# Where the T sums, the residual and the first sub-tile's columns stand in a hand-ordered transformer layer on eight cores

## The chip, the cores and the metric

The kernel runs on the 8 cores of one Trainium2 chip. Each core computes 16 of the 128 graphs alone; nothing is exchanged. The time is device microseconds of the slowest core: 300.01 us, the median of 3 runs (299.95 to 319.79).

## The reference

One layer of a graph transformer over x of shape (128, 64, 512), with a boolean 64 x 64 mask for each graph, 8 heads of 64, and a hidden width of 2048:

```python
nx = _layernorm(x, ln1_g, ln1_b)
q = (nx @ Wq + bq).reshape(B, S, HEADS, HEAD_DIM)
k = (nx @ Wk + bk).reshape(B, S, HEADS, HEAD_DIM)
v = (nx @ Wv + bv).reshape(B, S, HEADS, HEAD_DIM)
scores = jnp.einsum('bqhd,bkhd->bhqk', q, k) / np.sqrt(HEAD_DIM)
scores = jnp.where(adj_mask[:, None, :, :], scores, NEG)
attn = jax.nn.softmax(scores, axis=-1)
out = jnp.einsum('bhqk,bkhd->bqhd', attn, v).reshape(B, S, H)
x = x + (out @ Wo + bo)
nx = _layernorm(x, ln2_g, ln2_b)
mlp = jax.nn.gelu(nx @ W1 + b1, approximate=False) @ W2 + b2
return x + mlp
```

All of it is float32.

## The kernel before

A core's 1024 tokens are 8 sub-tiles of 128 rows (two graphs each), in two tiles of four. Every float32 product is made of three products of rounded parts: an operand is split into hi (rounded, ScalarE, `ACT.Copy` into float32r) and lo (the difference, on GpSimd for weights and on VectorE for activations), and hi*lo + hi*hi + lo*hi are summed in PSUM. Here PE is TensorE, ACT ScalarE, DVE VectorE, POOL GpSimd, SP SyncE.

Five engines run five lists of steps, all written out by hand; each step waits for counting semaphores and each engine works through its list strictly in order. So the order of the calls in the source is the order of the work, and a step that waits holds everything behind it on its engine. SP issues all loads in a fixed order: x of sub-tiles 0 and 1, four chunks of Wv, x of 2 and 3, then Wq, Wk and the rest.

The V stage (the first 26 us). For sub-tile m DVE makes the row statistics (`row_stats`, L870, and `mean_and_variance`, L875 and L877), POOL the power -1/2 (`norm_power`, L465), DVE z (`normalise`, L884). PE turns z (`turn`, L1227: four transposes), and the columns are scaled by the layer norm's weights: for sub-tile 0 on DVE (`full_zT0`, L893), for the others on ACT (`full_zT`, L609). Then zT_hi (`hi_zT`, L618, ACT) and zT_lo (`lo_zT`, L899, DVE). `first_v(t)` makes V of sub-tile t from 12 products of 128x512 (L1214), in three passes over four chunks; it may put a turn in front of its k-th product. The parts of Wv come from `cut_hi` (L596, ACT) and `cut_lo` (L471 on POOL, L904 on DVE for chunk 3). Warm-up products of the identity matrix (L1392) fill PE before that. Then come the four Q and four K units (`unit`, L1155 to L1157).

The middle (134 to 175 us). W1's product is done with one level of a Strassen-Winograd scheme: the activation halves B11, B12, B21, B22 are combined into T1 to T4 by `right_sum(m)` on DVE, four 128x256 additions or subtractions in SBUF for each of the sub-tiles m = 12 to 15 (L968, L969, L971, L973); POOL makes the like sums of the weights (`sums`, L490) and their lo parts (`left_lo`, L513). `right_hi` (ACT, L703) and `right_lo` (DVE, L979) split T2, T3, T4. At the same time tile 1's attention ends: `attend(7)` on PE, `lo_o(7)` on DVE (L937: oT_lo), `project_out(7)` on PE (L1155 to L1157), `residual(n)` on DVE (L946: adds the projection to the rows and frees its bank, for which the hidden product two steps later waits), then the second layer norm. `down(r)` multiplies the r-th piece of the hidden layer by W2: four sub-tiles of three products each. It needs h_hi and h_lo (`cut_h`: L956 and L960 on DVE; for r >= 8 the rounding is ACT's L688), and the h parts have two buffers. DVE's list between the two, before the change, reads:

```python
normalise(2 * SUBS - 2)
lo_o(SUBS - 1)
right_sum(SUBS + SL + 1)
cut_h(0)
residual(SUBS - 1)
```

SUBS is 8, SL 4, KC 4.

## Time and profile before

| | |
|---|---|
| median of 3 runs | 300.01 us (299.95 to 319.79) |
| the profiled execution, its own time | 299.98 us |
| span of its slowest core | 298.3 us (all cores 293.1 to 298.3) |
| PE busy | 286.0 us (96%) |
| DVE, ACT, POOL busy | 176.7 (59%), 142.5 (48%), 157.2 us (53%) |
| chain that ended last | PE 80%, DVE 5%, issue 5%, ACT 4%, DMA 3%, POOL 2% |

The span is from the first to the last instruction of a core; the time of an execution also has what lies around it. "Busy" of PE counts modelled ends of pipelined products, so the starts of products tell the pace better. In a timeline a row shows start, duration, engine, line and operation, and in brackets how long the engine had idled before it and what ended that. A row with x4 is four instructions, and its duration the sum of theirs.

### The profile page before, as it was taken

The page shows a single profiled execution, that of the slowest core. Times are in us where ns is not written, and L with a number is a line of the kernel's source. Part 1 is how long each engine was busy: PE and PEld are TensorE (multiplying, and loading weights), DVE is VectorE, ACT ScalarE, POOL GpSimd, SP SyncE. Part 2 cuts the span into 40 slices and gives each one's busy share as a digit, 9 for nine tenths or more (in the row PEclk, how much of TensorE's full clock was granted, in tenths as well). Part 3 has the DMA queues.
Part 4 walks back from the last instruction along what each step waited for, and adds up shares of the span by engine and source line. Part 5 has one row for each costly group of instructions (what it writes and reads, how often), then busy time and mean ns, then how long its engine had stood idle before and what let it go on. Part 6 is the DMA issues. An engine that isn't in the chain of part 4 may idle for free.

```text
span 298.3 us, 5329 instructions; the slowest of 8 cores (293.1 to 298.3 us)
## 1 busy us (share of the span) xinstructions
PE 286.0 (96%) x1741; PEld 231.3 (78%) x1741; DVE 176.7 (59%) x271; ACT 142.5 (48%) x274; POOL 157.2 (53%) x128
## 2 busy tenths in 40 slices
PE   6889999999999999996989999999999999999995
PEld 5668888777877877875767888888888888888884
DVE  3758631676584657669899974575844645232233
ACT  2567379332475556567755336623435443333230
POOL 1525973890044007976740586998989996000000
PEclk9999999999999999999999999999999999999999
DMA  5998100004004000160298002131364300000003
GB/s 133 316 298 246 51 0 3 0 2 143 0 3 144 0 2 0 36 212 3 95 227 242 1 0 61 48 102 40 79 205 142 143 0 0 2 1 0 0 0 141
DMA packets 16298, 23.29 MB, mean 78 GB/s; under 512 B 1416, under 2 KB 8720, under 8 KB 16272
## 3 DMA queue, kind: packets, MB, share of 16 engines
q1 hardware_dynamic: 16256, 22.96, 25.6%
q8 instruction: 14, 0.23, 0.3%
q14 instruction: 12, 0.10, 0.1%
q10 hardware_dynamic: 16, 0.00, 0.0%
HBM read 20.86 MB, written 2.10 MB: 77 GB/s over the span
## 4 chain that ended last, share of the span: by engine, by line
PE 80%; DVE 5%; issue 5%; ACT 4%; DMA 3%; POOL 2%; SPq 0%; DVEq 0%; ACTq 0%; POOLq 0%
PE ps_unit L1155 12%; PE ps_unit L1157 11%; PE ps_unit L1156 11%; PE ps_o L1157 5%; PE ps_o L1155 5%; PE ps_o L1156 5%; PE ps_pair L1155 5%; PE ps_pair L1157 4%; PE ps_pair L1156 4%; PE ps_unit L1214 3%; PE ps_pT L1155 2%; PE ps_pT L1157 2%; PE ps_pT L1156 2%; ACT zT_full L609 2%; DMA left_raw<-W 1%
## 5 line engine op out<-in xcount | busy, mean ns | idle before, releaser
L471 POOL TENSOR_TENSOR w_lo<-w_raw,w_hi 128x512 fp32r<-128x512 f32 x24 | 33.4, 1411 | 16.9 <-ACT w_hi L596 16.9
L490 POOL TENSOR_TENSOR left_raw<-left_raw,left_raw 128x512 f32<-128x512 f32 x24 | 35.0, 1466 | 13.8 <-DVE T_lo L979 10.2
L960 DVE TENSOR_TENSOR h_lo<-h,h_hi 128x512 fp32r<-128x512 f32 x24 | 23.5, 980 | 21.5 <-ACT h_hi L688 20.6
L513 POOL TENSOR_TENSOR left_part<-left_raw,left_part 128x512 fp32r<-128x512 f32 x20 | 28.5, 1448 | 7.1 <-ACT left_part L695 7.1
L465 POOL TENSOR_TENSOR rstd<-var_eps,neg_half 128x1 f32<-128x1 f32 x16 | 9.5, 598 | 37.5 <-DVE var_eps L877 37.5
L1157 PE MATMUL ps_o<-w_hi,h_lo 128*128 128x512 f32 x64 | 24.9, 389 | 0.0
L1155 PE MATMUL ps_o<-w_lo,h_hi 128*128 128x512 f32 x64 | 24.9, 389 | 0.0
L1156 PE MATMUL ps_o<-w_hi,h_hi 128*128 128x512 f32 x64 | 24.9, 389 | 0.0
L676 ACT ACTIVATE h<-h,cols_sb 128x512 f32<-128x512 f32 x16 | 11.5, 716 | 23.6 <-DVE h L994 23.6
L688 ACT ACTIVATE h_hi<-h 128x512 fp32r<-128x512 f32 x16 | 10.1, 632 | 24.8 <-PE ps_o L1157 23.7
L695 ACT ACTIVATE left_part<-left_raw 128x512 fp32r<-128x512 f32 x20 | 11.6, 621 | 19.5 <-POOL left_raw L490 19.5
L960 DVE TENSOR_TENSOR h_lo<-snap,h_hi 128x512 fp32r<-128x512 f32 x8 | 5.9, 742 | 17.1 <-ACT h_hi L688 17.1
L609 ACT ACTIVATE yT_full<-ps_zT,cols_sb 128x128 f32<-128x128 f32 x32 | 12.0, 460 | 7.5 <-PE ps_zT L1227 7.5
L899 DVE TENSOR_TENSOR zT_lo<-zT_full,zT_hi 128x512 fp32r<-128x512 f32 x8 | 5.5, 691 | 15.8 <-ACT zT_hi L618 15.8
L1155 PE MATMUL ps_unit<-yT_lo,w_hi 128*128 128x512 f32 x28 | 11.9, 424 | 2.7 <-DVE rows L946 2.7
L1155 PE MATMUL ps_pair<-w_lo,h_hi 128*128 128x512 f32 x32 | 12.8, 399 | 1.7 <-DVE h_lo L960 1.5
L870 DVE BATCH_NORM_STATS2 stats<-rows 128x6 f32<-128x512 f32 x16 | 11.1, 692 | 5.4 <-DMA rows<-x 4.6
L1157 PEld LDWEIGHTS ps_o<-w_hi,h_lo 128*128 128x128 f32 x64 | 12.0, 188 | 2.5
L1156 PEld LDWEIGHTS ps_o<-w_hi,h_hi 128*128 128x128 f32 x64 | 12.0, 188 | 2.5
L1155 PEld LDWEIGHTS ps_o<-w_lo,h_hi 128*128 128x128 f32 x64 | 12.0, 188 | 2.5
L596 ACT ACTIVATE w_hi<-w_raw 128x512 fp32r<-128x512 f32 x24 | 13.8, 623 | 0.0
L884 DVE TENSOR_SCALAR z<-rows,moments,rstd 128x512 f32<-128x512 f32 x12 | 10.8, 901 | 4.8 <-POOL rstd L465 4.8
(186 smaller groups left out, 831.6 us busy)
## 6 DMA issues: line engine op xcount, KB each, us to landing
left_raw<-W SPq DMA_DIRECT2D x28, 256.0 KB, 4.3
w_raw<-W SPq DMA_DIRECT2D x16, 256.0 KB, 7.0
rows<-x SPq DMA_DIRECT2D x8, 256.0 KB, 8.9
w_raw<-W SPq DMA_DIRECT2D x2, 1024.0 KB, 6.3
out<-rows SPq DMA_DIRECT2D x8, 256.0 KB, 2.2
wv_raw<-Wv SPq DMA_DIRECT2D x4, 256.0 KB, 7.0
wq_raw<-Wq SPq DMA_DIRECT2D x4, 256.0 KB, 8.6
wk_raw<-Wk SPq DMA_DIRECT2D x4, 256.0 KB, 9.1
```

Source lines behind the costliest of these rows:

```text
L471: pool.tensor_tensor(lo, raw, hi.bitcast(FP32), ALU.subtract).then_inc(w_ready_pool, 1)
L490: pool.tensor_tensor(out[:, :, :], a[:, :, :], b[:, :, :], sign).then_inc(left_sums, 1)
L513: pool.tensor_tensor(lo[:, :, :], raw[:, :, :], hi[:, :, :].bitcast(FP32), ALU.subtract)\
L596: act.activation(hi, raw, ACT.Copy).then_inc(w_hi_ready, 1)
L609: act.activation(full[:, c, :], turned(m)[:, c, :], ACT.Identity, bias=beta_col[:, c:c + 1], scale=g_col[:, c:c + 1]).then_inc(zT_full_rea ...
L676: ins = act.activation(h_rows(r), h_rows(r), ACT.Gelu, bias=b1_col[:, c:c + 1])
L695: act.activation(hi[:, :, :], raw[:, :, :], ACT.Copy).then_inc(left_hi_ready, 1)
L870: dve.bn_stats(stats[:, m, :], rows[:, m % SUBS, :]).then_inc(stats_ready, 1)
L960: dve.tensor_tensor(h_lo[:, q % 2, :], h_rows(q), h_hi[:, q % 2, :].bitcast(FP32), ALU.subtract)\
L1155: pe.matmul(ps, lhs_hi, rhs_lo, start=start, stop=False, skip_group_check=adds_on)
L1156: pe.matmul(ps, lhs_hi, rhs_hi, start=False, stop=False, skip_group_check=adds_on)
L1157: return pe.matmul(ps, lhs_lo, rhs_hi, start=False, stop=stop, skip_group_check=adds_on)
```

## The change

In front, DVE makes the first sub-tile's columns before z of sub-tile 1, wv_lo of chunk 3 before the mean of sub-tile 2, and zT_lo(1) before z of sub-tile 3. PE's turn of sub-tile t + 1 stands inside `first_v(t)` behind one or two products (before, the turn of t + 2 stood there, deeper in, and turn 1 ahead of all); seven warm-up products stand where three and two stood. POOL makes its third wv_lo before the power of sub-tile 2, and ACT moves the columns of sub-tile 3 behind V of sub-tile 1 and the first wq_hi.

In the middle, `right_sum(12)` stands behind residual(6) and its statistics, `right_sum(13)` behind the lo part of h(2), the other two follow one lo part later, `lo_o(7)` stands in front of z of sub-tile 6, and the rounding of h(2) to h(7) moves from DVE to ACT.

PE in the V stage, from the turn of sub-tile 0 on (ps_zT and ps_pT are the turns' banks, ps_unit0 and 1 those of V; wv_hi_43 and wv_lo_44 the parts of Wv), before:

```order
L1227 MATMUL ps_zT<-ident,z_68 128x128 x4
L1392 MATMUL ps_unit0<-ident 128x128 x3
L1227 MATMUL ps_pT<-ident,z_68 128x128 x4
L1392 MATMUL ps_unit0<-ident 128x128 x2
L1214 MATMUL ps_unit0<-wv_hi_43,zT0_hi_55 128x512 x4
L1214 MATMUL ps_unit0<-wv_hi_43,zT0_lo_57 128x512 x4
L1214 MATMUL ps_unit0<-wv_lo_44,zT0_hi_55 128x512 x2
L1227 MATMUL ps_zT<-ident,z_68 128x128 x4
L1214 MATMUL ps_unit0<-wv_lo_44,zT0_hi_55 128x512 x2
L1214 MATMUL ps_unit1<-wv_hi_43,zT0_hi_55 128x512 x4
```

and now:

```order
L1235 MATMUL ps_zT<-ident,z_68 128x128 x4
L1400 MATMUL ps_unit0<-ident 128x128 x7
L1222 MATMUL ps_unit0<-wv_hi_43,zT0_hi_55 128x512
L1235 MATMUL ps_pT<-ident,z_68 128x128 x4
L1222 MATMUL ps_unit0<-wv_hi_43,zT0_hi_55 128x512 x3
L1222 MATMUL ps_unit0<-wv_hi_43,zT0_lo_57 128x512 x4
L1222 MATMUL ps_unit0<-wv_lo_44,zT0_hi_55 128x512 x4
L1222 MATMUL ps_unit1<-wv_hi_43,zT0_hi_55 128x512 x2
L1235 MATMUL ps_zT<-ident,z_68 128x128 x4
L1222 MATMUL ps_unit1<-wv_hi_43,zT0_hi_55 128x512 x2
L1222 MATMUL ps_unit1<-wv_lo_44,zT0_hi_55 128x512 x4
```

The turn of sub-tile 1 (ps_pT) stands behind the first product instead of ahead of all, and each later turn stands two products into the V block ahead of the one that needs it.

DVE in the V stage, from z of sub-tile 0 on, before:

```order
L884 TENSOR_SCALAR z<-rows,moments,rstd 128x512
L875 BN_AGGR moments<-stats 128x2
L877 TENSOR_SCALAR var_eps<-moments 128x1
L884 TENSOR_SCALAR z<-rows,moments,rstd 128x512
L893 TENSOR_SCALAR zT_full<-ps_zT,ln_cols 128x128 x4
L899 TENSOR_TENSOR zT_lo<-zT_full,zT_hi 128x4x128
L870 BN_STATS stats<-rows 128x6
L875 BN_AGGR moments<-stats 128x2
L877 TENSOR_SCALAR var_eps<-moments 128x1
L870 BN_STATS stats<-rows 128x6
L884 TENSOR_SCALAR z<-rows,moments,rstd 128x512
L875 BN_AGGR moments<-stats 128x2
```

and now:

```order
L893 TENSOR_SCALAR z<-rows,moments,rstd 128x512
L884 BN_AGGR moments<-stats 128x2
L886 TENSOR_SCALAR var_eps<-moments 128x1
L902 TENSOR_SCALAR zT_full<-ps_zT,ln_cols 128x128 x4
L893 TENSOR_SCALAR z<-rows,moments,rstd 128x512
L908 TENSOR_TENSOR zT_lo<-zT_full,zT_hi 128x4x128
L879 BN_STATS stats<-rows 128x6
L913 TENSOR_TENSOR wv_lo<-wv_raw,wv_hi 128x512
L884 BN_AGGR moments<-stats 128x2
L886 TENSOR_SCALAR var_eps<-moments 128x1
L879 BN_STATS stats<-rows 128x6
L893 TENSOR_SCALAR z<-rows,moments,rstd 128x512
```

The columns of sub-tile 0 (zT_full) stand ahead of z of sub-tile 1, and wv_lo stands between the statistics and the mean of sub-tile 2.

DVE in the middle, from the end of the softmax of sub-tile 7 (probs<-probs,rowrec) on, before:

```order
L931 TENSOR_TENSOR probs<-probs,rowrec 128x512
L968 TENSOR_TENSOR yT_full<-yT_full 128x2x128
L969 TENSOR_TENSOR yT_full<-yT_full 128x2x128
L971 TENSOR_TENSOR t_raw<-yT_full 128x2x128
L973 TENSOR_TENSOR yT_full<-yT_full,t_raw 128x2x128
L946 TENSOR_TENSOR rows<-ps_unit,rows 128x512
L870 BN_STATS stats<-rows 128x6
L875 BN_AGGR moments<-stats 128x2
L877 TENSOR_SCALAR var_eps<-moments 128x1
L884 TENSOR_SCALAR z<-rows,moments,rstd 128x512
L937 TENSOR_TENSOR oT_lo<-ps_o,oT_hi 128x4x64 x2
L968 TENSOR_TENSOR yT_full<-yT_full 128x2x128
```

and now:

```order
L940 TENSOR_TENSOR probs<-probs,rowrec 128x512
L955 TENSOR_TENSOR rows<-ps_unit,rows 128x512
L879 BN_STATS stats<-rows 128x6
L884 BN_AGGR moments<-stats 128x2
L886 TENSOR_SCALAR var_eps<-moments 128x1
L975 TENSOR_TENSOR yT_full<-yT_full 128x2x128
L976 TENSOR_TENSOR yT_full<-yT_full 128x2x128
L978 TENSOR_TENSOR t_raw<-yT_full 128x2x128
L980 TENSOR_TENSOR yT_full<-yT_full,t_raw 128x2x128
L946 TENSOR_TENSOR oT_lo<-ps_o,oT_hi 128x4x64 x2
L893 TENSOR_SCALAR z<-rows,moments,rstd 128x512
L963 CAST h_hi<-h 128x512
```

The four T sums (yT_full, t_raw) stood ahead of the residual of sub-tile 6 (rows<-ps_unit) and stand now behind its mean and variance; oT_lo stands ahead of z, and the second set of sums has left the place ahead of h_hi.

On ACT the six roundings (L687 after the change) stand between the gelus: h_hi(2) behind the second pair of w_hi, h_hi(3) and h_hi(4) behind their gelus, h_hi(5), (6) and (7) behind the parts of T2, behind gelu(7) and behind the parts of T4. Each waits until PE has done the piece of two before.

The diff, without the warm-up's constant and the definitions that only rename:

```diff
@@ gpsimd @@
             cut_lo(V_CHUNK)
             cut_lo(V_CHUNK + 1)
+            cut_lo(V_CHUNK + 2)
             norm_power(2)
-            cut_lo(V_CHUNK + 2)
             norm_power(3)
@@ scalar @@
+            def hi_h(r):
+                i, k = (r - 2) // FC, (r - 2) % FC
...
+                    act.wait_ge(mlp_done, (FC - 1) * i + k + 1)
+                act.wait_ge(h_ready, r + 1)
+                act.activation(h_hi[:, r % 2, :], h_rows(r), ACT.Copy).then_inc(late_h_hi_ready, 1)
...
+            out_unit(0, 1)
+            cut_hi(Q_CHUNK)
             full_zT(3)
-            out_unit(0, 1)
             hi_zT(3)
-            cut_hi(Q_CHUNK)
...
             gelu(2)
             cut_hi(W2_CHUNK + 6)
             cut_hi(W2_CHUNK + 7)
+            hi_h(2)
             gelu(3)
+            hi_h(3)
             full_zT(SUBS + SL + 3)
             gelu(4)
+            hi_h(4)
+            gelu(5)
+            gelu(6)
             right_hi("T2")
-            gelu(5)
+            hi_h(5)
             right_hi("T3")
-            gelu(6)
+            gelu(7)
+            hi_h(6)
             right_hi("T4")
-            gelu(7)
+            hi_h(7)
@@ vector @@
-                if q < PAIRS:
-                    if q >= 2:
-                        dve.wait_ge(mlp_done, q - 1)
+                if q < 2:
                     dve.tensor_copy(h_hi[:, q % 2, :], h_rows(q)).then_inc(h_hi_ready, 1)
                     dve.wait_ge(h_hi_ready, q + 1)
                 else:
-                    dve.wait_ge(late_h_hi_ready, q - PAIRS + 1)
+                    dve.wait_ge(late_h_hi_ready, q - 1)
...
+                if name == "T2":
+                    dve.wait_ge(right_sums, 4 * SL)
...
             mean_and_variance(1)
+            full_zT0()
             normalise(1)
-            full_zT0()
             lo_zT(0)
             row_stats(2)
+            cut_lo(V_CHUNK + KC - 1)
             mean_and_variance(2)
             row_stats(3)
             normalise(2)
             mean_and_variance(3)
-            cut_lo(V_CHUNK + KC - 1)
+            lo_zT(1)
             normalise(3)
-            lo_zT(1)
             lo_zT(2)
...
                 divide(n + 1)
-                if n == SUBS - 2:
-                    right_sum(SUBS + SL)
                 residual(n)
                 row_stats(SUBS + n)
                 mean_and_variance(SUBS + n)
+            right_sum(SUBS + SL)
+            lo_o(SUBS - 1)
             normalise(2 * SUBS - 2)
-            lo_o(SUBS - 1)
-            right_sum(SUBS + SL + 1)
             cut_h(0)
...
             cut_h(2)
+            right_sum(SUBS + SL + 1)
+            cut_h(3)
             right_sum(SUBS + SL + 2)
-            cut_h(3)
             right_sum(SUBS + SL + 3)
@@ tensor @@
-                    if k == turn_next_at:
-                        turn(t + 2)
+                    if k == turn_at:
+                        turn(t + 1)
...
             turn(0)
             warm_up(WARM_UP[1])
-            turn(1)
-            warm_up(WARM_UP[2])
-            first_v(0, 10)
-            first_v(1, 8)
-            first_v(2)
+            first_v(0, 1)
+            first_v(1, 2)
+            first_v(2, 2)
             first_v(3)
```

## Rows read from the trace of the kernel before

**Rows 1.** Spans and granted clock of the cores.
```profile
core 3: 297.9 us, clock 0.999
...
core 6: 298.3 us, clock 0.999
```

**Rows 2.** What PE waited for on core 3: us in total, times, longest.
```profile
PE ps_unit L1155 <- DVE rows L946: 1.7, 1, 1.7
PE ps_pair L1155 <- DVE h_lo L960: 1.5, 2, 1.3
```

**Rows 3.** Timeline of core 6, 134 to 160 us: start, us, engine, line.
```profile
135.88 4.64 POOL L513 TENSOR_TENSOR left_part<-left_raw,left_part 128x512 fp32r<-128x512 f32 x3 [1.70 <-ACT left_part L695]
136.44 1.52 DVE L968 TENSOR_TENSOR yT_full<-yT_full 128x256 f32<-128x256 f32 x1
...
141.24 0.68 DVE L946 TENSOR_TENSOR rows<-ps_unit,rows 128x512 f32<-128x512 f32 x1
...
142.07 0.47 PE L1155 MATMUL ps_unit<-yT_lo,w_hi 128*128 128x512 f32 x1 [2.67 <-DVE rows L946]
...
143.93 5.59 POOL L471 TENSOR_TENSOR w_lo<-w_raw,w_hi 128x512 fp32r<-128x512 f32 x4
...
145.42 0.74 DVE L937 TENSOR_TENSOR oT_lo<-ps_o,oT_hi 128x256 fp32r<-128x256 f32 x2
...
147.11 0.39 PE L1155 MATMUL ps_unit<-wo_lo,oT_hi 128*128 128x512 f32 x1
...
148.03 0.63 ACT L669 ACTIVATE h<-h 128x512 f32<-128x512 f32 x1
...
150.77 0.69 DVE L960 TENSOR_TENSOR h_lo<-h,h_hi 128x512 fp32r<-128x512 f32 x1
...
151.71 0.47 PE L1155 MATMUL ps_pair<-w_lo,h_hi 128*128 128x512 f32 x1 [1.28 <-DVE h_lo L960]
...
158.16 0.42 DVE L968 TENSOR_TENSOR yT_full<-yT_full 128x256 f32<-128x256 f32 x1
```

**Rows 4.** Windows of cores 6 (two) and 4 (two): busy us by engine, granted clock.
```profile
150.00:175.00 25.00, 23.35 (x104) 18.56 (x103) 23.64 (x37) 13.13 (x27) 10.27 (x8) 1.00 0.49 131
175.00:250.00 75.00, 75.00 (x332) 62.10 (x332) 43.67 (x52) 30.66 (x51) 69.06 (x50) 1.00 0.27 82
...
7.00:12.00 5.00, 2.71 (x19) 2.16 (x20) 3.37 (x7) 1.90 (x4) 1.78 (x2) 1.00 1.03 316
12.00:17.00 5.00, 5.00 (x17) 3.60 (x17) 4.06 (x9) 2.94 (x7) 3.99 (x4) 0.66 0.97 254
```

**Rows 5.** Timeline of core 6, 7 to 27 us.
```profile
7.31 1.09 PE L1227 MATMUL ps_zT<-ident,z 128*128 128x128 f32 x4 [0.69 <-DVE z L884]
...
8.32 1.41 DVE L884 TENSOR_SCALAR z<-rows,moments,rstd 128x512 f32<-128x512 f32 x1 [0.80 <-POOL rstd L465]
...
9.65 1.35 DVE L893 TENSOR_SCALAR zT_full<-ps_zT,ln_cols 128x128 f32<-128x128 f32 x4
...
11.10 0.63 ACT L618 ACTIVATE zT_hi<-zT_full 128x512 fp32r<-128x512 f32 x1 [3.46 <-DVE zT_full L893]
11.63 1.66 ACT L596 ACTIVATE wv_hi<-wv_raw 128x512 fp32r<-128x512 f32 x3
...
11.98 1.93 PE L1214 MATMUL ps_unit<-wv_hi,zT_hi 128*128 128x512 f32 x4 [0.55 <-ACT zT_hi L618]
...
13.82 0.55 POOL L465 TENSOR_TENSOR rstd<-var_eps,neg_half 128x1 f32<-128x1 f32 x1 [0.15 <-DVE var_eps L877]
...
16.19 0.63 PE L1227 MATMUL ps_zT<-ident,z 128*128 128x128 f32 x4 [0.89 <-DVE z L884]
...
18.11 1.50 ACT L609 ACTIVATE zT_full<-ps_zT,ln_cols 128x128 f32<-128x128 f32 x4
...
26.04 0.39 PE L1155 MATMUL ps_unit<-zT_lo,wq_hi 128*128 128x512 f32 x1
```

**Rows 6.** x2's load on core 6: the DMA that SyncE issued at 3.96 us.
```profile
DMA to landing us min/median/max: 7.4/7.4/7.4
```

More of the change, by code:

```diff
@@ L44 @@
 STASH = 8
-WARM_UP = (9, 3, 2)
+WARM_UP = (9, 7)
 STREAM = [("unit", n) for n in range(UNITS + SL + 1)] + [("project", 0)]
@@ L677, in gelu @@
                 ins.then_inc(h_ready, 1)
-            def gelu_and_hi(r):
-                gelu(r)
+            def hi_h(r):
                 i, k = (r - 2) // FC, (r - 2) % FC
@@ L688, in gelu_and_hi @@
                 act.activation(h_hi[:, r % 2, :], h_rows(r), ACT.Copy).then_inc(late_h_hi_ready, 1)
+            def gelu_and_hi(r):
+                gelu(r)
+                hi_h(r)
             def left_hi(j):
@@ L1194, in unit, with first_v @@
                 ins.then_inc(unit_done, 1)
-            def first_v(t, turn_next_at=None):
+            def first_v(t, turn_at=None):
                 await_bank(("unit", t))
```

## The prediction, made before the changed kernel was run

> **What bounds the kernel now.** I read the page first: TensorE (PE) is busy 96% of the span, so only its idle pieces and the two ends can give anything back. The view of all cores comes next, because the metric is the slowest core: core 6 has 298.3 us and core 3, typical of the others that end late, 297.9 [rows 1]. The waits of PE on core 3 name the two idle pieces in the middle: 1.7 us for VectorE's (DVE) residual add (L946), and 1.5 us in two waits for h_lo (L960) [rows 2]; in the timeline of core 6 they are 2.67 and 1.28 us ahead of the PE instructions at 142.07 and 151.71 [rows 3]. After that nothing idles: from 175 to 250 us PE is busy 75.00 of 75.00 us with 332 products, 0.226 us each [rows 4]. So whatever PE wins before 175 us is kept to the end, unless a feeder falls behind.
>
> The timeline of the first 27 us shows the V stage [rows 5]. The first product starts at 11.98 and the first Q product at 26.04. Its 48 products need 48 x 0.226 = 10.9 us and the two sets of transposes inside about 1.1, so of 14.06 us some 2.1 is idle or spread waiting.
>
> **The V stage, step by step (core 6).** Before, z1 (L884) takes 1.41 us beside a POOL instruction, and the columns of sub-tile 0 (L893) stand behind it, from 9.65 to 11.00 [rows 5]. Now the columns go first. The turn of sub-tile 0 ends at 7.31 + 1.09 = 8.40, so they run 8.47 to 9.82. zT_hi(0) follows on ScalarE (ACT) after 0.10 us for 0.63 (9.92 to 10.55). The first product came 11.98 - 11.10 = 0.88 us after that step's start, so it starts at 10.80: 1.18 us earlier. z1 now runs 9.8 to 10.4, between two POOL instructions, and is there when PE turns sub-tile 1 at 11.03 to 11.6.
>
> ACT is the next limit. Three wv_hi of 0.55 each (L596, 1.66 for three) end at 12.1; the columns of sub-tile 1 (L609, 1.50) and zT_hi(1) end at 14.3, so first_v(1) can start at 14.6. PE ends first_v(0) about then: its last two products wait for POOL's third wv_lo, and POOL's last two, about 1.4 us each, run back to back from the second wv_hi at 11.1, which makes 13.9 to 14.1.
>
> x2 bounds DVE: issued at 3.96, it lands 7.4 us later, at 11.35 [rows 6]. Its statistics (0.69) run 11.45 to 12.15, wv_lo(3) to 13.1, mean and variance to 13.6. POOL's power (L465) now stands behind its third wv_lo (14.0) and takes 0.55 [rows 5]; z2 is ready at 15.2. The turn at the third place of first_v(1) wants it at 15.1 and waits about 0.2. First_v(1), 12 products and four transposes, ends at 18.05. Its turn ends at 15.85, ACT needs 0.10 + 1.50 + 0.10 + 0.63 from there plus 0.25 to PE, so first_v(2) starts at 18.4. The same loop once more (0.45 for two products, 0.45 for the turn, 2.6 for ACT) gives first_v(3) at 21.95 and Q at 24.7. That is 26.04 - 24.7 = 1.3 us gained. For Q the last weight parts come at 24.8 (POOL, chunk 2, wanted at 26.1) and 25.5 (DVE, chunk 3, wanted at 26.7): hidden.
>
> Bounds of this term: nothing, if each turn waits as long as before; and 2.9 us, if the 48 products and three turns follow 10.80 without a gap (10.80 + 10.9 + 1.4 = 23.1). I take 1.3. The extra warm-up products (7 in place of 3 + 2) stand where PE has nothing to do and cost nothing.
>
> **The T sums, step by step (core 6).** Before, the four sums of sub-tile 0 stand ahead of residual(6). They start at 136.44 and take 1.52, about 1.5, 1.5 and 0.4 us, while POOL runs L513 (135.88 to 140.52); the same L968 takes 0.42 at 158.16, where POOL is idle [rows 3]. So residual(6) starts only at 141.24, though PE's project_out(6) ended about 139.4 - 1.36 (six products) - 0.9 (eight transposes) = 137.1. Now residual(6) runs 137.2 to 137.9, and hidden(7), wanted at 142.07 - 2.67 = 139.40, doesn't wait. Gain 2.67 us on core 6, 1.7 on core 3 [rows 2].
>
> What is late next is oT_lo(7). project_out(7), at 147.11 before, is wanted at 144.44. DVE does statistics, mean and variance until 139.2, then the sums. POOL's last L513 holds the first until about 140.6. POOL's power and its four w_lo (5.59 us for four [rows 3]) now follow at once, since the statistics come 4 us earlier. The second sum slips in by 141.1, the third and fourth wait a POOL instruction each: 142.6 and 144.0. oT_lo takes 0.74, so it is there at 144.75: a new wait of 0.4 us with the semaphore. On core 3 the same sequence ends at 144.3 against a want of about 145: no wait.
>
> Then down(0). Before, h_lo(0) ended at 150.77 + 0.69 = 151.46 and PE idled 1.28. Now DVE does z of sub-tile 6 (1.4 beside POOL, as the 1.41 above) to 146.2, and the split of h(0) once ACT's gelu(0) is done: 148.66 before [rows 3], 2.6 earlier with PE, 146.1; beside POOL's last w_lo it ends at 147.8 or so. PE arrives at 151.71 - 1.28 - 2.67 + 0.4 = 148.2. The 1.28 goes too.
>
> In the down stage six roundings of h move from DVE to ACT. ACT has the time (13.13 busy of 25.00 us from 150 to 175 [rows 4]). Each waits for the end of down(q-2), then costs 0.63 on ACT and 0.69 on DVE (h_lo) with two semaphores: 1.6 us inside down(q-1), which has 12 products and 2.71 us. The one place where it is close is down(4): two full T sums (4 x 0.42 each with POOL idle, 3.2 us) stand ahead of h_lo(4), which ends at about 159.9 against a want of 159.6. I charge 0.3 us. T2's and T3's parts come some 3.7 us earlier than before, and POOL's sums(1), which waits for them, moves along with PE.
>
> **The sum.** Core 6: 1.3 + 2.67 - 0.4 + 1.28 - 0.3 = 4.5, so 293.8 us. Core 3: 1.3 + 1.7 + 1.3 - 0.3 = 4.0, so 293.9. The profiled execution took 299.98 us with a span of 298.3: 1.7 lies around it. That gives 295.5. The median of the runs shown, 300.01, is the same as the profiled execution, so no correction.
>
> **Rules of the skill that speak against it.** The rows show a DVE instruction with two SBUF inputs at 0.42 us alone and 1.52 beside POOL [rows 3]. The Trainium skill, "SBUF — State Buffer", Who interferes with whom, says that such an instruction and a GpSimd one that reads SBUF exclude each other for a whole instruction. By that rule none of the four sums slips in, which is the first rival below; the trace agrees for three of the four.
>
> **Rivals.**
> *The locks take half of it.* POOL's w_lo now start at about 141 instead of 143.9, right beside the moved sums. If the second sum also waits a whole POOL instruction, the set ends at 145.4, oT_lo at 146.15, and project_out(7) waits 1.8 in place of 0.4; if h_lo(4) or the statistics of x2 lose one more turn of 1.1, another 0.7 to 1.1 goes. For it: three of four sums took 1.5 us. Against: the last took 0.4. 295.5 + 1.4 + 0.5 = 297.4.
> *The V part doesn't do what it says.* The loop from turn to columns to zT_hi on ACT and x2's landing set the pace as before, and the 1.18 us of the start are waited away at turn 2 or at the third wv_lo. For it: x2 lands at 11.35, and the power moves behind a third wv_lo. Against: before, z2 held PE until 16.19 [rows 5], a microsecond later than I get now. 295.5 + 1.3 = 296.8.
> *Everything goes.* No new wait in the middle (+0.7) and a V stage nearly without gaps (+1.4): 293.4.
> *Slower: TensorE's clock.* On core 4 the granted clock is 0.66 from 12 to 17 us, after 5 us with PE busy only 2.71 [rows 4], so the first V products ran partly at the 1.2 GHz level, and there the gaps between them hid it. The new order leaves one product, then a turn, then waits for wv_hi. If the low level holds there, each product costs 0.226 us more; the gain of 4.5 is gone after 20 such products, and the whole V stage would cost 48 x 0.226 = 10.9, 306.4 us. With about 30 of them it is 302. Against: core 6 has 0.999 over its span [rows 1], and the idle time ahead of the first product gets shorter. By the Trainium skill, "TensorE: Matmul & The Clock Gate", What's actually happening, the low level is the default and activity releases it. The trace agrees in that the low clock follows the least busy stretch.
>
> **How the numbers follow.** Forecast 0.60, the locks 0.18, V part idle 0.09, everything goes 0.09, clock 0.04. 295.5 us. The range holds the first three and the upper part of the fourth: 293.7 (a V stage 1 us better and a middle 0.8 better) to 298.2 (both losses together). Faster by over 2%, which is about what a measurement of this kernel can tell from no change, means below 294.0: everything goes, and the lowest part of the forecast's own spread, 0.12. Slower by over 2% (over 306.0) only with the clock low in the whole V stage: 0.02. Within 2%: 0.86.
>
> **What would show it.** The first V product about 1.2 us earlier relative to the first x statistics, and Q's first product about 1.3; waits of some 0.3 us for zT_hi ahead of first_v(2) and (3); no wait of PE for L946's successor (now L955); a wait under 0.6 us for oT_lo ahead of project_out(7); down(0) without a wait over 0.3; PE busy without idle from there. A wait over 1 us at oT_lo or at an h_lo would make the forecast wrong in the middle, Q's start less than 0.5 us earlier would make it wrong in front, and a granted clock under 0.9 in the V stage of several cores would bring in the slower case.

## The result, and the profile after

The changed kernel took 295.65 us (median of 4 runs, 295.12 to 295.90) against 299.98 us for the kernel before, run beside it on the same chip. The ratio is 0.9851, with a 95% interval of 0.9832 to 0.9869: 4.3 us less. Eight of the twelve experiments ran on two other chips, where TensorE's granted clock was lower in every run (the kernel before took 308.4 us there with core clocks of 0.95 to 0.99, and 319.88 us with 0.90 to 0.97), so of these eight the waits and the length of the V stage are used, not the times.

The profiled execution of the changed kernel took 295.9 us, with a span of 294.4 and so 1.5 us around it. Its page, first line and busy times (busy us, share of the span, count of instructions), and the first line of its chain:

```profile
span 294.4 us, 5345 instructions; the slowest of 8 cores (292.6 to 294.4 us)
...
PE 286.2 (97%) x1745; PEld 231.8 (79%) x1745; DVE 168.1 (57%) x265; ACT 146.8 (50%) x280; POOL 156.7 (53%) x128
...
PE 79%; ACT 6%; DMA 4%; issue 4%; DVE 3%; POOL 2%; SPq 1%; DVEq 0%; ACTq 0%; POOLq 0%
```

PE is as busy as before, 0.2 us more, in a span that is 3.9 us shorter (each page shows its slowest core: 6 before, 1 now). DVE has 8.6 us less, ACT 4.3 more: ACT has the six roundings of h (0.63 us each, 3.8 together), and DVE lost them and part of what it used to wait inside instructions beside POOL. The chain has 3% of DVE where there were 5%.

All cores, span and granted clock:

```profile
core 1: 294.4 us, clock 1.000
...
core 6: 292.6 us, clock 1.000
core 7: 294.0 us, clock 0.994
```

Core 6, the slowest before with 298.3 us [rows 1], is now the fastest. The 5.7 us on it aren't the gain of the kernel: the slowest core is another one now, for a reason that lies in the first 26 us (below).

What PE waited for on core 1: us in total, times, longest.

```profile
PE ps_unit L1400 <- POOL ident L459: 1.9, 1, 1.9
PE ps_zT L1235 <- DVE z L893: 1.1, 2, 0.9
PE ps_pT L1259 <- DVE probs L940: 0.8, 1, 0.8
PE ps_pair L1163 <- DVE h_lo L967: 0.4, 1, 0.4
PE ps_unit L1222 <- ACT zT_hi L618: 0.3, 2, 0.2
```

Against [rows 2], the line of 1.7 us for the residual's rows is gone, on all eight cores, and of 1.5 us for h_lo 0.4 is left. There is no line for oT_lo. The first line is the start of the program and was there before. The wait of 0.8 us for probs, the division of the softmax of sub-tile 7, is on six cores here; before, it was on cores 2, 3 and 4 only. The two waits for z are a short one of 0.17 us at the first turn and one of 0.88 us at the turn of sub-tile 2.

The middle of core 1, start and duration in us, engine, line (in brackets the idle time ahead of it and what ended that):

```profile
135.45 4.23 POOL L513 TENSOR_TENSOR left_part<-left_raw,left_part 128x512 fp32r<-128x512 f32 x3 [1.64 <-ACT left_part L698]
135.47 1.83 DVE L940 TENSOR_TENSOR probs<-probs,rowrec 128x512 f32<-128x512 f32 x1
...
137.22 0.68 DVE L955 TENSOR_TENSOR rows<-ps_unit,rows 128x512 f32<-128x512 f32 x1
...
137.55 0.63 PE L1259 MATMUL ps_pT<-ident,probs 128*128 128x128 f32 x4 [0.83 <-DVE probs L940]
...
139.19 0.77 DVE L975 TENSOR_TENSOR yT_full<-yT_full 128x256 f32<-128x256 f32 x1
...
139.64 0.73 POOL L465 TENSOR_TENSOR rstd<-var_eps,neg_half 128x1 f32<-128x1 f32 x1
...
139.88 0.41 DVE L976 TENSOR_TENSOR yT_full<-yT_full 128x256 f32<-128x256 f32 x1
...
140.22 0.41 DVE L978 TENSOR_TENSOR t_raw<-yT_full 128x256 f32<-128x256 f32 x1
...
140.34 2.87 POOL L471 TENSOR_TENSOR w_lo<-w_raw,w_hi 128x512 fp32r<-128x512 f32 x2
...
140.74 1.32 DVE L980 TENSOR_TENSOR yT_full<-yT_full,t_raw 128x256 f32<-128x256 f32 x1
...
142.61 0.76 DVE L946 TENSOR_TENSOR oT_lo<-ps_o,oT_hi 128x256 fp32r<-128x256 f32 x2 [0.55 <-ACT oT_hi L648]
...
143.28 0.54 DVE L893 TENSOR_SCALAR z<-rows,moments,rstd 128x512 f32<-128x512 f32 x1
...
147.99 0.47 PE L1163 MATMUL ps_pair<-w_lo,h_hi 128*128 128x512 f32 x1
...
151.31 0.47 PE L1163 MATMUL ps_pair<-w_lo,h_hi 128*128 128x512 f32 x1 [0.35 <-DVE h_lo L967]
```

Read it against [rows 3], which is core 6 and began its statistics 0.5 us later. The residual starts at 137.22 where it started at 141.24. The four sums run from 139.19 to 142.06: 2.9 us, where the forecast had 4.8. The reason is in POOL's rows: between the last L513 and the first w_lo there is only the small power instruction, from 139.64 to 140.37, and the second and third sum fall into it at 0.41 us each; the first has only the tail of L513 beside it and the fourth the first w_lo. So DVE is through early enough to idle 0.55 us for ACT's oT_hi, oT_lo ends at 143.37 and makes nobody wait (project_out(7), which needs it, starts at 144.78), and down(0) starts at 147.99 without an idle time. Of PE only two idle pieces are left from 133 to 180 us, those with brackets above: 0.83 us for the division of the softmax, and 0.35 us for h_lo(1).

The kernel before had one core on which the middle already went well. On its core 0 POOL's first L513 began only at 134.25, so that three of the four sums started ahead of it (timeline of core 0, before):

```profile
133.54 0.42 DVE L968 TENSOR_TENSOR yT_full<-yT_full 128x256 f32<-128x256 f32 x1
...
134.73 1.32 DVE L973 TENSOR_TENSOR yT_full<-yT_full,t_raw 128x256 f32<-128x256 f32 x1
...
135.98 0.68 DVE L946 TENSOR_TENSOR rows<-ps_unit,rows 128x512 f32<-128x512 f32 x1
```

There PE did not wait for the residual at all and 0.8 us for h_lo, and core 0 was the fastest of the eight with 293.1 us. So what the sums' place costs depends on what POOL does beside them.

The V stage of core 1:

```profile
8.06 1.37 DVE L902 TENSOR_SCALAR zT_full<-ps_zT,ln_cols 128x128 f32<-128x128 f32 x4 [1.06 <-PE ps_zT L1235]
...
9.34 1.18 DVE L893 TENSOR_SCALAR z<-rows,moments,rstd 128x512 f32<-128x512 f32 x1
...
10.52 0.67 PE L1222 MATMUL ps_unit<-wv_hi,zT_hi 128*128 128x512 f32 x1
...
11.92 0.69 DVE L879 BATCH_NORM_STATS2 stats<-rows 128x6 f32<-128x512 f32 x1 [0.79 <-DMA rows<-x]
...
12.53 1.55 DVE L913 TENSOR_TENSOR wv_lo<-wv_raw,wv_hi 128x512 fp32r<-128x512 f32 x1
...
16.03 0.63 PE L1235 MATMUL ps_zT<-ident,z 128*128 128x128 f32 x4 [0.88 <-DVE z L893]
```

The columns stand first and end at 9.43, and the first product starts 6.5 us after the core's first x statistics, 7.4 before (each core starts its work at its own time, so stages are counted from there). Then x2's statistics wait for the landing until 11.92, wv_lo on DVE takes 1.55 us beside POOL's own wv_lo, and the turn of sub-tile 2 waits 0.88 us for z2. That gives all of it back on this core. Only cores 1 and 5 had this; on core 6 wv_lo kept its short time, and z2's turn starts without an idle time:

```profile
11.95 0.83 DVE L913 TENSOR_TENSOR wv_lo<-wv_raw,wv_hi 128x512 fp32r<-128x512 f32 x1 [0.27 <-ACT wv_hi L596]
...
15.35 0.63 PE L1235 MATMUL ps_zT<-ident,z 128*128 128x128 f32 x4
```

Two stretches sort the gain. From the first x statistics to the first Q product: 21.45 us before and 20.4 now, as medians of the eight cores. From there to the end of the span: 271.8 and 268.7. So 3.0 us come from the middle and 1.1 from the V stage. In five further traces with the same front (from the experiments below) the first stretch is 20.4 to 20.8 us, so the figure for the V stage is good to some 0.4 us. And the metric is the slowest core: the first stretch is 21.5 us on core 1, as before, and 22.2 on core 7.

### The profile page after: what moved, and what is told of

Its sections match the earlier page's. It is cut to its first block, busy times and chain, and to the rows that moved or that the text cites. A ratio compares the mean times of both kernels' runs of the same rounds, so it can differ in the third digit from the quotient of the medians.

```text
span 294.4 us, 5345 instructions; the slowest of 8 cores (292.6 to 294.4 us)
## 1 busy us (share of the span) xinstructions
PE 286.2 (97%) x1745; PEld 231.8 (79%) x1745; DVE 168.1 (57%) x265; ACT 146.8 (50%) x280; POOL 156.7 (53%) x128
## 4 chain that ended last, share of the span: by engine, by line
PE 79%; ACT 6%; DMA 4%; issue 4%; DVE 3%; POOL 2%; SPq 1%; DVEq 0%; ACTq 0%; POOLq 0%
PE ps_unit L1163 12%; PE ps_unit L1165 11%; PE ps_unit L1164 11%; PE ps_o L1163 5%; PE ps_o L1165 5%; PE ps_o L1164 5%; PE ps_pair L1163 4%; PE ps_pair L1165 4%; PE ps_pair L1164 4%; ACT zT_full L609 3%; DMA rows<-x 3%; PE ps_pT L1163 2%; PE ps_pT L1165 2%; PE ps_pT L1164 2%; DMA left_raw<-W 2%
## 5 line engine op out<-in xcount | busy, mean ns | idle before, releaser
L513 POOL TENSOR_TENSOR left_part<-left_raw,left_part 128x512 fp32r<-128x512 f32 x20 | 27.8, 1416 | 7.6 <-ACT left_part L698 7.6
L687 ACT ACTIVATE h_hi<-h 128x512 fp32r<-128x512 f32 x22 | 13.9, 633 | 29.2 <-PE ps_o L1165 28.1
L465 POOL TENSOR_TENSOR rstd<-var_eps,neg_half 128x1 f32<-128x1 f32 x16 | 9.7, 610 | 35.2 <-DVE var_eps L886 35.2
L1163 PE MATMUL ps_unit<-zT_lo,wk_hi 128*128 128x512 f32 x32 | 13.2, 413 | 0.0
L1163 PE MATMUL ps_unit<-zT_lo,wq_hi 128*128 128x512 f32 x32 | 12.8, 399 | 0.2 <-ACT v L626 0.2
```

What stands on the lines that cost most here:

```text
L513: pool.tensor_tensor(lo[:, :, :], raw[:, :, :], hi[:, :, :].bitcast(FP32), ALU.subtract)\
L687: act.activation(h_hi[:, r % 2, :], h_rows(r), ACT.Copy).then_inc(late_h_hi_ready, 1)
L1163: pe.matmul(ps, lhs_hi, rhs_lo, start=start, stop=False, skip_group_check=adds_on)
```

## The experiments

Each stretch named "to Q" below is the one from a core's first x statistics to its first Q product, and "the rest" the one from there to the end of its span, as medians of eight cores. The first four kernels ran together on one chip (before: 300.18 us). The next four ran on a second chip (before: 308.4 us), the last four on a third (before: 319.88 us).

**The middle alone.** The kernel before with the changed lists of `vector` and `scalar` from the middle on, and the old front. Cut to its core:

```diff
-                if n == SUBS - 2:
-                    right_sum(SUBS + SL)
                 residual(n)
...
+            right_sum(SUBS + SL)
+            lo_o(SUBS - 1)
             normalise(2 * SUBS - 2)
-            lo_o(SUBS - 1)
-            right_sum(SUBS + SL + 1)
...
+            hi_h(2)
             gelu(3)
+            hi_h(3)
```

> The kernel before with the middle's edits alone (T sums, oT_lo, roundings of h), the V stage as before. Theory (two separate waits of TensorE, whose gains add): after the V stage everything is as in the changed kernel, so the stretch from the first Q product to the end is some 3.6 us shorter and the time is about 296.4 us. Rival (the middle alone carries all of the gain, because the slowest core's V stage is set by the landing of Wv and x): 295.7 us, the changed kernel's time.

Measured: 296.64 us, ratio 0.9888 (0.9873 to 0.9903), so 3.4 us gained; the rest is 268.8 us, as in the changed kernel, and to Q 21.45, as before. The theory holds, with a middle worth 3.0 us where it said some 3.6.

**The V stage alone.** The kernel before with the new front and the old middle. Cut to its core:

```diff
+            full_zT0()
             normalise(1)
-            full_zT0()
...
-            first_v(0, 10)
-            first_v(1, 8)
-            first_v(2)
+            first_v(0, 1)
+            first_v(1, 2)
+            first_v(2, 2)
```

> The kernel before with the V stage's edits alone. Theory: most cores reach the first Q product about 1 us earlier after their first x statistics, the stretch behind it is unchanged, and the time is 0.5 to 1.3 us shorter: about 299.1 us. Rival (landings set the slowest core): 300.0 us, with the waits for zT_hi and z2 grown by what was gained.

Measured: 299.34 us, ratio 0.9974 (0.9965 to 0.9983): 0.8 us gained, with 20.7 to Q, 0.75 earlier than before, and the rest at 272.1. The two parts add up, 3.4 + 0.8 = 4.2 of 4.3 us.

**Only the four sums of sub-tile 0 moved.** One edit to the kernel before:

```diff
                 divide(n + 1)
-                if n == SUBS - 2:
-                    right_sum(SUBS + SL)
                 residual(n)
                 row_stats(SUBS + n)
                 mean_and_variance(SUBS + n)
+            right_sum(SUBS + SL)
             normalise(2 * SUBS - 2)
```

> The kernel before with one edit: the first set of T sums stands behind the residual of sub-tile 6 and its mean and variance; the second set stays ahead of h(0). Theory (VectorE's list up to h_lo(0) is what counts, and it holds the same instructions in both): the wait for the residual goes, but h_lo(0) ends when it did, at about 151.4 on the clock of before, and down(0) waits 3 to 4 us in place of 1.3; the time is 299.5 to 300.0 us. Rival (the wait for the residual is worth its length): 1.7 to 2.7 us shorter, 297.3 to 298.3 us.

Measured: 297.65 us, ratio 0.9927 (0.9903 to 0.995), 2.2 us gained. My theory fell and the rival was right. I had kept DVE's list at its old length, and said that what goes at the residual comes back at down(0), since the same work stands ahead of h_lo(0). Timeline of core 5:

```profile
139.98 0.77 DVE L968 TENSOR_TENSOR yT_full<-yT_full 128x256 f32<-128x256 f32 x1
140.43 0.73 POOL L465 TENSOR_TENSOR rstd<-var_eps,neg_half 128x1 f32<-128x1 f32 x1
140.68 0.41 DVE L969 TENSOR_TENSOR yT_full<-yT_full 128x256 f32<-128x256 f32 x1
141.01 0.41 DVE L971 TENSOR_TENSOR t_raw<-yT_full 128x256 f32<-128x256 f32 x1
141.13 2.87 POOL L471 TENSOR_TENSOR w_lo<-w_raw,w_hi 128x512 fp32r<-128x512 f32 x2
141.53 1.32 DVE L973 TENSOR_TENSOR yT_full<-yT_full,t_raw 128x256 f32<-128x256 f32 x1
```

The list gets shorter by being moved: these four take 2.9 us instead of the 4.8 they took from 136.44 to 141.24 on core 6 before [rows 3] (3.8 to 4.8 on seven cores, 2.5 on core 0), because POOL's power (L465) stands beside them where L513 stood. And POOL, which had waited for that variance, starts its w_lo earlier, on core 6 at 141.00 instead of 143.93 [rows 3], and is out of DVE's way earlier. What comes back at down(0) is 0.6 us (core 1):

```profile
148.48 0.47 PE L1154 MATMUL ps_pair<-w_lo,h_hi 128*128 128x512 f32 x1 [0.60 <-DVE h_lo L960]
```

The rest is 269.6 us, so this one move gives 2.2 of the middle's 3.0.

**The sums first again**, in the changed kernel, all else kept:

```diff
                 divide(n + 1)
+                if n == SUBS - 2:
+                    right_sum(SUBS + SL)
                 residual(n)
                 row_stats(SUBS + n)
                 mean_and_variance(SUBS + n)
-            right_sum(SUBS + SL)
             lo_o(SUBS - 1)
```

> The changed kernel with the first set of T sums ahead of the residual of sub-tile 6 again, all else as changed. Theory: the residual is late again by 1.7 to 2.7 us (TensorE waits for it), but with the second set gone from in front of h(0) that one is early enough, so down(0) gains nothing back: 1.7 to 2.5 us slower than the changed kernel, about 297.7 us. Rival (the second set's move alone carries the middle, by the same end of h_lo(0)): within 0.5 us of the changed kernel.

Measured: 298.39 us, ratio 0.9934 (0.9921 to 0.9947) where the changed kernel has 0.9851, so 2.5 us of the gain are lost; the rest is 270.75, 2.0 longer. The theory holds, the rival fell. Core 1's timeline shows the old picture:

```profile
137.12 1.49 DVE L975 TENSOR_TENSOR yT_full<-yT_full 128x256 f32<-128x256 f32 x1
...
141.66 0.47 PE L1164 MATMUL ps_unit<-yT_lo,w_hi 128*128 128x512 f32 x1 [1.75 <-DVE rows L955]
```

Down(0) had no wait on any core, as the theory said. Put in or taken out, the place of these four instructions is worth 2.0 to 2.2 us in the rest, and 2.2 and 2.5 in the time. That settles the cause of the larger part.

**The roundings of h(2) to h(7) back on DVE**, in the changed kernel: the six `hi_h` calls on ACT go, and `cut_h` makes them again. ACT's list between the gelus goes back to its old order with them (the parts of T2, T3 and T4 each stand one or two gelus earlier), so it is the roundings' move together with that order which is tried here.

```diff
-                if q < 2:
+                if q < PAIRS:
+                    if q >= 2:
+                        dve.wait_ge(mlp_done, q - 1)
                     dve.tensor_copy(h_hi[:, q % 2, :], h_rows(q)).then_inc(h_hi_ready, 1)
```

> The changed kernel with the roundings of h(2) to h(7) back on VectorE, the T sums and the V stage as changed. Theory (the places of the T sums carry the middle, the roundings only keep room on VectorE in the down stage): 0.42 us more on VectorE for each of six pieces, of which 0 to 1 us shows as waits of TensorE for h_lo; 295.7 to 296.7 us. Rival (without the roundings' move VectorE is too full for the two sets of sums behind h(2)): down(3) and down(4) wait over 1 us each, 297.5 us or more.

Measured: 304.84 us (before 308.4). What PE waited for on core 1:

```profile
PE ps_pair L1156 <- DVE h_lo L960: 1.7, 3, 1.1
```

1.7 us in three waits, on every core 1.6 or 1.7, against 0.4 in one in the changed kernel. So the roundings' move is worth 1.3 us of waits at down(2) and down(4) (down(1) waits its 0.35 in both), more than the 0 to 1 of the theory; the rival had over 1 us at two places, and there is one. The longest, 1.11 us, is at down(4), the place that the prediction had named as close: with the roundings on DVE it is over the edge, with them on ACT it has no wait. The worth of one part depends on where the others stand: moving the sums alone gave 2.2 of the middle's 3.0 us with the roundings still on DVE, and yet taking the roundings' move out of the finished kernel costs 1.3, where two sets of sums stand in a row ahead of h(4).

**z2 ahead of x3's statistics, and wv_lo behind the mean:**

```diff
             row_stats(2)
-            cut_lo(V_CHUNK + KC - 1)
             mean_and_variance(2)
-            row_stats(3)
+            cut_lo(V_CHUNK + KC - 1)
             normalise(2)
+            row_stats(3)
```

> The changed kernel with mean, variance and z of sub-tile 2 drawn forward on VectorE: statistics(2), mean(2), wv_lo(3), z(2), statistics(3). Theory (in the V stage z2 holds the turn inside V of sub-tile 1, because wv_lo(3) blocked by GpSimd stands ahead of mean(2)): TensorE's wait for z2, 0.4 to 1.4 us by core, goes, and the first Q product comes 0.5 to 0.9 us earlier; about 295.0 us. Rival (ScalarE's chain from turn to zT_hi sets the pace anyway): the waits for zT_hi grow by what z2 gave, within 0.3 us of the changed kernel.

Measured: 303.13 us (before 308.4), and 20.5 us to Q in the median, as in the changed kernel with 20.4. As stated the theory fell, and it stood on a misreading: the waits of 0.4 to 1.4 us for z that it names are, on six of the eight cores, those of the first turn (sub-tile 0), ahead of everything that was moved. Z2 was waited for on two cores only, 0.88 us each on 1 and 5. Where DVE's wv_lo is long beside POOL's, the edit does what it was made for. Core 0 of this run (wv_lo, then z2's turn):

```profile
12.47 1.46 DVE L913 TENSOR_TENSOR wv_lo<-wv_raw,wv_hi 128x512 fp32r<-128x512 f32 x1
...
15.24 0.63 PE L1235 MATMUL ps_zT<-ident,z 128*128 128x128 f32 x4 [0.23 <-DVE z L893]
```

With a long wv_lo (1.46, 1.70 and 1.83 us on cores 0, 4 and 7) Q comes 20.2, 20.7 and 20.3 us after the statistics, against 21.5 and 20.9 on the two such cores of the changed kernel. The median of the eight doesn't move, since on the other cores nothing had waited for z2. PE waits 0.15 to 0.19 us for zT_hi at each of the two later V blocks, with the edit and without. That fits a pace set by the loop from turn to columns (1.50 us) to zT_hi (0.63) on ACT; ACT's list itself was not changed in a run, so this last step is argued, not shown.

**POOL waits for the softmax of sub-tile 7** ahead of its first L513:

```diff
             norm_power(SUBS + SL + 1)
+            pool.wait_ge(probs_ready, SUBS)
             left_lo(0)
```

> The changed kernel with one wait more: GpSimd starts the lo parts of the first weight sums only when the softmax of sub-tile 7 is divided. Theory (a VectorE instruction with two SBUF inputs and a GpSimd one exclude each other): the division (L940) takes 0.69 us in place of 1.7 to 1.8 and TensorE's wait of 0.8 us for it goes on the cores that had it; the lo parts end some 1.5 us later and may then hold the T sums by up to one instruction. 0.3 to 0.8 us shorter than the changed kernel, about 295.1 us. Rival (the long division is not GpSimd's doing): the division keeps its 1.7 us, the time stays at 295.7.

Measured: 303.88 us (before 308.4). Timeline of core 3:

```profile
136.70 0.69 DVE L941 TENSOR_TENSOR probs<-probs,rowrec 128x512 f32<-128x512 f32 x1
137.60 4.02 POOL L513 TENSOR_TENSOR left_part<-left_raw,left_part 128x512 fp32r<-128x512 f32 x3 [2.56 <-ACT left_part L699]
...
140.39 1.51 DVE L977 TENSOR_TENSOR yT_full<-yT_full 128x256 f32<-128x256 f32 x1
...
149.03 0.47 PE L1164 MATMUL ps_pair<-w_lo,h_hi 128*128 128x512 f32 x1 [0.81 <-DVE h_lo L968]
```

The division takes 0.69 us on all eight cores, where it took 1.83 on core 1 of the changed kernel and 0.83 to 1.80 on five others, and only POOL's neighbour was moved: the lock between the two is shown by this. The wait for it is another matter. PE still waits 0.4 to 1.3 us for the short division on cores 2, 4, 5, 6 and 7, so the lock alone doesn't make that wait; what else does stays open. And POOL's three L513 now end at 141.6, the second sum is again a whole POOL instruction long, and h_lo(0) is waited for 0.81 us on this core, where it made nobody wait (the 0.35 us at h_lo(1) are gone in turn). The stall is moved, not removed. What is left over of it can't be told from these times.

**Only the columns ahead of z1**, one edit to the kernel before:

```diff
             mean_and_variance(1)
-            normalise(1)
             full_zT0()
+            normalise(1)
             lo_zT(0)
```

> The kernel before with one edit: the first sub-tile's columns in front of z of sub-tile 1, TensorE's order as before. Theory (the turns' places, not the first product, set the V stage): turn(1) still stands ahead of the first V product and now waits for a later z of sub-tile 1, turn(2) still waits for z2; the first Q product is within 0.3 us of before, 299.7 to 300.2 us. Rival (the start is what counts): the first V product and Q each 0.5 to 1.1 us earlier, 299.1 us, the time of the kernel with all of the front's edits.

Measured: 307.13 us (before 308.4). The first V product isn't earlier on core 1 (7.6 us after the statistics, 7.4 before), since turn 1 and its warm-up still stand ahead of it, but Q comes 20.7 us after them in the median, 21.45 before. The theory, no more than 0.3 us, fell. Timeline of core 1:

```profile
9.60 0.54 DVE L884 TENSOR_SCALAR z<-rows,moments,rstd 128x512 f32<-128x512 f32 x1
```

z1 takes 0.54 us in its new place, 1.41 in the old one beside POOL's wv_lo [rows 5]. DVE is free 0.9 us earlier, and with it all that follows. So a change of place gains again by the neighbour that it leaves. This one swap gives 0.7 of the V stage's 1.1 us, as much as the whole front gave in the experiment with the V stage alone (0.75). The kernel before shows the same thing without any edit. On its cores 0, 5 and 7 POOL's wv_lo came later and z1 was short (core 0):

```profile
7.64 0.55 DVE L884 TENSOR_SCALAR z<-rows,moments,rstd 128x512 f32<-128x512 f32 x1 [0.80 <-POOL rstd L465]
```

There Q came 20.6, 20.6 and 20.8 us after the statistics; on the five cores where z1 took 1.40 to 1.57 us it came at 21.45 to 21.6.

**The last four** repeat on a third chip: the changed kernel, z2 first, z2 first together with POOL's wait for the softmax (their two diffs stand above), and the columns alone.

> The changed kernel itself, on the chip of the next three, so that they are compared with it there. All theories: 0.985 of the kernel before, 295.7 us.

> The changed kernel with mean, variance and z of sub-tile 2 drawn forward on VectorE, once more. Theory (wv_lo(3) blocked by GpSimd ahead of mean(2) holds the turn): the first Q product 0.3 to 0.8 us earlier after the first statistics than in the changed kernel beside it, 295.2 us. Rival (ScalarE's chain sets the pace, or the landing of x2): the same time as the changed kernel within 0.3 us.

> Both edits: z2 first, and GpSimd's lo parts of the first weight sums behind the division of sub-tile 7. Theory (the wait for the division goes, but GpSimd's work then lies beside the T sums and the split of h(0)): 0.4 us of the 0.8 us won comes back as a wait for h_lo(0); within 0.5 us of the kernel with z2 first. Rival (the wait of 0.8 us is won in full): 294.4 us.

> The kernel before with the first sub-tile's columns in front of z of sub-tile 1, once more. Theory (revised after the first run: z of sub-tile 1 no longer waits for a GpSimd instruction, so VectorE is free earlier and z2 with it): the first Q product 0.6 us earlier after the first statistics than before though the first V product is not earlier; 299.4 us. Rival (the turns' places alone set the V stage): 300.0 us.

Measured, with 319.88 us before: 316.56, 316.13, 315.88 and 319.12 us. To Q: 20.5 us for the changed kernel, 20.7 with z2 first, 20.3 with both edits, 20.7 with the columns alone. So z2 first gives no earlier Q in the median a second time, and the columns alone again give most of the V stage's gain (the kernel before has no trace on these two chips; its 21.45 is from the trace above). The first V product came 6.9 us after the statistics in the median of the last kernel, so that it isn't earlier holds for core 1 of the first trace and not in general. With both edits together PE no longer waits for the division on any core, and for h_lo 0.2 to 0.5 us on seven of them. Single runs of one kernel here spread by 2 to 4 us, so differences of 0.4 to 0.7 us between the medians settle nothing: a kernel better than the changed one is neither shown nor excluded.

## Why the prediction was right, step by step

The forecast of 295.5 us stands against 295.65. Its mechanism is the right one, two waits of PE in the middle that go and a shorter V stage; that the number fits to 0.15 us is in part luck. The two cores that were worked out came out faster than forecast: core 6 with 292.6 us (293.8), core 3 with 293.2 (293.9). The time is set by core 1 (294.4), which was not worked out. The middle gave more than its terms, 4.6 us on core 6 where 2.67 - 0.4 + 1.28 - 0.3 = 3.25 stood, while the V stage of the slowest core gave nothing; the two errors pull opposite ways, and with the 1.5 us around the span (1.7 forecast) they come out even.

*The residual's wait goes:* right. 1.7 and 2.67 us before [rows 2, 3], none now.

*A new wait of 0.4 us for oT_lo(7):* not there. The step that failed is the length of the four sums, forecast as 4.8 us with the first ending when L513 does and the last two waiting a POOL instruction each. They took 0.77, 0.41, 0.41 and 1.32: one of them waits for a w_lo, not two, since POOL's power is in between for 0.73 us. This term was 1.9 us too long, and 1.4 us of room was left between oT_lo and project_out(7) on core 1.

*down(0) without its wait of 1.28 us:* right (147.99, no idle time). The z of sub-tile 6 ahead of it took 0.54 us, forecast as 1.4.

*0.3 us left at down(4):* the size is right and the place is wrong. 0.3 to 0.4 us is left at down(1), for h_lo(1), on cores 0 to 5; down(4) has none. The roundings on ACT are what keeps down(4) free: 1.11 us of wait there with them on DVE.

*PE busy without idle from down(0) on:* right but for h_lo(1). Earlier in the middle, six cores have the wait of 0.8 us for the division, for which the forecast has no term; core 3 had it before as well, and core 6 has it neither before nor after, so the two sums don't suffer by it.

*The V stage gives 1.3 us:* right on the core that it was worked out for. Core 6 has its z2 turn without a wait, the two later V blocks at 18.45 and 22.05 us (forecast 18.4 and 21.95) and Q at 24.90 (24.7), 1.2 us earlier after its statistics than before. Its first product came 1.5 us earlier where 1.18 was forecast, and a part of that is luck: the turn of sub-tile 0 took 0.63 us, 1.09 before [rows 5]. Over all cores the V stage gives 1.1 us in the median and, by the kernel with the front alone, 0.8 in the time. The gaps for zT_hi at the two later V blocks were 0.16 and 0.17 on core 1, forecast 0.35. What failed is that one core was taken as the model for all. On cores 1 and 5 x2's statistics ended later, wv_lo on DVE took 1.55 and 1.79 us beside POOL's instead of the forecast 0.95 (0.83 on core 6), and z2's turn waited 0.88 us instead of 0.2. And on core 7 it is Wv's landing (timeline):

```profile
9.90 0.63 ACT L596 ACTIVATE wv_hi<-wv_raw 128x512 fp32r<-128x512 f32 x1 [4.58 <-DMA wv_raw<-Wv]
...
11.30 0.47 PE L1222 MATMUL ps_unit<-wv_hi,zT_hi 128*128 128x512 f32 x1 [2.25 <-ACT zT_hi L618]
```

The first chunk of Wv keeps ACT idle for 4.58 us, zT_hi(0) is held behind wv_hi, and the first product comes 7.2 us after the statistics. On this core another order of DVE's list would not bring it earlier, as it is ACT that is held. It isn't always core 7: with the roundings on DVE it was core 0 (idle 4.15 us), with the sums first again core 6 (4.97).

*The locks take half (297.4):* not so. The rule that the rival rested on, in the Trainium skill, "SBUF — State Buffer", Who interferes with whom, is borne out by the division (0.69 us with POOL away, 1.83 beside it). The last of the four sums before, which was counted against this rival, had no POOL instruction beside it, as L513 had ended at 140.52 [rows 3], and so says nothing against it. What failed was the assumption that POOL's large instructions would follow each other without a gap.
*The V part idle (296.8):* not so in the median, with 20.4 us to Q against 21.45; on core 1, which set the time, it came true (21.5 us in both), at turn 2 as it says, by x2's landing and the long wv_lo. *Everything goes (293.4):* nearly so in the middle, not in the V stage, where z2's waits on two cores and the late landing on core 7 remain.
*TensorE's clock:* it shows on one core and costs little. Windows of core 7: busy us by engine, granted clock.

```profile
7.00:12.00 5.00, 2.75 (x24) 2.51 (x23) 2.73 (x7) 2.10 (x5) 1.88 (x3) 1.00 0.99 315
12.00:17.00 5.00, 5.00 (x18) 3.64 (x17) 3.98 (x10) 3.21 (x8) 3.85 (x4) 0.66 1.01 315
```

It is the pattern of core 4 before [rows 4]: 2.75 us busy of 5, then 0.66 for the next 5. It fell on the core whose Wv came late; from 15 to 17 us its clock is 0.88, from 17 to 19 us 1.00. Core 7 reached its first product 1.3 us later than most cores (7.2 after 5.9) and Q 1.9 us later (22.16 after 20.25), so by estimate from these four numbers the low stretch cost 0.6 us at most. Behind the V stage nothing of it is left: core 7's rest, 267.7 us, is among the shortest.

## What to carry to other kernels

The length of an engine's list isn't a sum of fixed durations: where two engines share a lock, moving a step changes what it stands beside, and a move that looks neutral in order can gain (2.9 us for four sums instead of 4.8, 0.54 for a z instead of 1.41) or only push the stall on (a division faster by 1.1 us, h_lo later by 0.5). So put a row of short, lockable instructions where the other engine has a small step, and write both engines' lists side by side before counting. Before a wait is blamed, look which instruction of a loop it stands ahead of: a sum over one line of the source mixed the first turn's wait with that of the third. And where the metric is the slowest of several cores, work the sum out for the core whose loads land last, too: the front was worth 1.1 us on the median core and 0.8 in the time, and nothing on the core that was slowest in the profile, of 1.3 worked out on one core.

## What the runs showed of the hardware that was not expected

The start of PE ran at two paces while the granted clock read 1.00 on both. The seven warm-up products, 14 passes, took 3.19 us on core 1 and 1.73 on core 7, and the four transposes ahead of them 1.09 and 0.63 us:

```profile
7.67 3.19 PE L1400 MATMUL ps_unit<-ident 128*128 128x128 f32 x14
```

```profile
7.32 1.73 PE L1400 MATMUL ps_unit<-ident 128*128 128x128 f32 x14
```

(core 1, then core 7). It cost core 1 the first product some 0.6 us, since PE came to it only at 10.5, 6.5 us after the statistics, where the cores at the quick pace wait 0.96 us for zT_hi and start at 5.9. The repeat of the changed kernel on the third chip had three cores at the slow pace. No run here tells what set it.

POOL's small power instruction (128x1) takes 0.55 us alone and 0.73 beside DVE's sums, while the sums beside it take 0.41, their time alone: the price of that meeting is paid by the small one.
